# Five last turns of a transformer block written out by hand: one order of pieces for all engines

## The chip, the cores and the metric

The kernel runs on one core of a Trainium2 chip (trn2). Its engines are PE (TensorE, matmul), DVE (VectorE), ACT (ScalarE), POOL (GpSimd) and SP (SyncE, which here only issues DMAs). Each runs its own list of instructions in order, and they meet at semaphores. The metric is the time of one execution on the device in microseconds (us).

## What is computed

The reference is one block with modulated layer norms on x of shape 4 x 1024 x 128 (fp32): a causal nearest-neighbour gate, then a mixture of 8 experts of which each token takes one.

```python
sa, ca, ga, sb, cb, gb = (silu(c) @ wmod) split in six, per batch
# |ga| and |gb| are raised to at least 0.25, sign kept
h = layernorm(x) * (1 + ca) + sa
out = gelu(h); out_norm = out / |out|
seq_sim[t] = max over s < t of out_norm[t] . out_norm[s]   # row 0: ema_sim
gate = 1 - alpha + alpha * exp(-tau * (w * seq_sim + (1 - w) * ema_sim))
x = x + ga * out * gate
h = layernorm(x) * (1 + cb) + sb
probs = softmax(h @ router_W + router_b); e = argmax(probs)
y = relu(h @ W1[e] + b1[e]) @ W2[e] + b2[e]
x = x + gb * probs[e] * y
```

## The kernel before

**First stage.** The 4096 tokens are eight units u of 512 tokens (four tiles of 128). A unit goes through a turn: norm, GELU, similarities to all earlier tokens of its batch (sims on PE into PSUM, nearest on DVE takes the row maximum), the gate (gated on PE, familiarity on DVE, novelty on ACT), residual on DVE, stats2 on DVE, a power -0.5 on POOL (rstd2_of, line 393), normed2 on ACT, turn_xn2 on PE (line 1070), h2T_out on ACT, turn_h2 on PE, and the router. Four loops over m, one for each of PE, DVE, ACT and POOL, put the steps of neighbouring units side by side: run_at(m + 1, work) does the work of unit m + 1 in turn m. The router runs in groups (GROUPS): units 0 and 1, units 2 and 3, then units 4, 5, 6 and 7 alone; router on PE (lines 1124 and 1129), router_a and router_b on DVE, rank on PE, place on DVE gives each token its row in a DRAM buffer, sorted by expert. POOL scatters a unit's rows there, four indirect DMAs of 128 rows (line 474, scatter). row_gates puts gate and token number into the rows, for units 0 to 3 on POOL, for 4 to 7 on ACT.

**Second stage.** Each expert's rows fill whole tiles of 128, 39 at most (TILES). A table holds expert and row for each. The first eight tiles (EARLY) are known after four units, from early_table_a to early_table_e; the rest after all units: counts (a matmul at line 1212 on PE), table_a and table_b on DVE (lines 985 to 1008). SP loads a tile's rows (load, line 342) into one of six slots; the load of a second round waits on t_fin, the count of finished outputs. Ahead of the late tiles SP also writes eight tiles of zero rows, one behind each expert's last row (line 357, the pads; their places come from table_a). A tile is a turn (transpose, line 1152), a first layer (four matmuls, line 1161), a second layer (four matmuls, line 1169, whose weights lie at an address from a register) on PE; a weight copy, a PSUM copy and a relu (lines 619, 621, 626) on ACT; a bias (line 877) and four output operations (lines 883 to 889) on DVE; an indirect store on POOL (line 505). tile_step(i, j, expert) does, on each engine, the turn of a tile n, the first layer of n - 1 and the second layer of n - 2. Steps 0 to 7 are early steps placed between the turns and behind them; late_steps is a loop of five passes with six steps each and three steps more. At the head of each pass PE, DVE and ACT each read eight expert numbers into registers (window, lines 288 to 296; the read is at line 293).

**Order around the change.** SP: loads of tiles 0 to 5 once the early table is there and units 0 to 3 are scattered, then the pads, then tiles 6 and 7, then a wait for the table, for all scatters and all pads, then tile 8 on. DVE: early steps 0 and 1 in turn 8, then router and place of the last groups, table_a and table_b, early steps 2 to 7, the loop. PE: early step 0 in turn 6, step 1 in turn 7, counts, steps 2 to 7, the loop.

## Time and profile before

| | |
|---|---|
| median of 3 runs | 219.06 us (219.05 to 219.25) |
| profiled execution | 216.9 us, span 214.8 us |
| mean granted TensorE clock | 0.929 |
| busy share PE, DVE, ACT, POOL | 83%, 74%, 57%, 52% |
| second layer, L1169 x312 | 42.8 us busy, mean 281 ns |
| first layer, L1161 x312 | 42.7 us busy, mean 281 ns |
| similarities, L1097 x96 | 40.9 us busy, mean 546 ns |
| scatter, L474 x32 | 32.0 us busy, mean 999 ns |

The span is that of one profiled execution from its first to its last instruction. The share of an engine is an average over stages with different limits, so what a change is worth is read from the stage that it touches. Matmuls overlap, and their ends are modelled: the spacing of starts is the better measure. The granted clock is 1.00 at the upper level (2.4 GHz) and 0.50 at the lower (1.2 GHz).

### The profile page before, as it was taken

Reading aid. Unit: us, or ns where it says so; the run is one execution under the profiler, and the core shown is the slowest. Engines: PE = TensorE matmul, PEld = TensorE weight load, DVE = VectorE, ACT = ScalarE, POOL = GpSimd, SP = SyncE. Lnnn points to the kernel's source line nnn. Section 1 sums busy time; section 2 is a strip of 40 time slices with the busy share of each in tenths; the row PEclk is TensorE's granted clock in tenths of the full one; section 3 lists DMA queues with packets and bytes.
Section 4 is the critical chain, followed back from the end, with each engine's and each line's share of the span. In section 5 each row is a group of like instructions: output and inputs, shape, how many; then the busy total and the mean of one; then the engine's idle time right before and its main releaser. Section 6 shows DMA issues by size and latency. Waiting matters only on the chain.

```text
span 214.8 us, 4754 instructions
## 1 busy us (share of the span) xinstructions
PE 177.4 (83%) x1209; PEld 144.3 (67%) x1210; DVE 159.3 (74%) x636; ACT 122.1 (57%) x278; POOL 111.1 (52%) x146
## 2 busy tenths in 40 slices
PE   4997886899949999878965669998998989899920
PEld 1744545577635856656554569898998989899810
DVE  3588884989987978988773697788687868868730
ACT  2146618794767558736188616666665657666400
POOL 7438321432697727984517764454454544545350
PEclk9999999699996969997997579999999999999985
DMA  5999960000021201125702497544444444443000
GB/s 154 269 315 331 322 220 0 3 2 3 37 111 74 79 0 74 74 111 151 261 2 111 154 327 253 148 124 133 112 130 117 114 134 126 126 121 106 29 2 0
DMA packets 18505, 26.63 MB, mean 124 GB/s; under 512 B 3082, under 2 KB 14128, under 8 KB 18488
## 3 DMA queue, kind: packets, MB, share of 16 engines
q1 hardware_dynamic: 14272, 17.94, 28.6%
q0 software_dynamic: 3296, 8.46, 10.9%
q10 hardware_dynamic: 920, 0.03, 0.3%
q8 instruction: 7, 0.11, 0.2%
q14 instruction: 10, 0.08, 0.1%
HBM read 14.99 MB, written 11.89 MB: 125 GB/s over the span
## 4 chain that ended last, share of the span: by engine, by line
PE 40%; DVE 8%; issue 5%; ACT 4%; POOL 1%; POOLq 1%; DVEq 0%; ACTq 0%
PE banks L1169 16%; PE banks L1161 15%; PE banks L1097 3%; PE banks L1152 2%; ACT xn L532 1%; PE banks L1129 1%; PE banks L1078 1%; DVE scaled L728 1%; ACT h2T L588 1%; PE banks L1070 1%; ACT rows L611 1%; POOLq L72 1%; POOL rstd L393 0%; PE banks L1060 0%; DVE rows L754 0%
## 5 line engine op out<-in xcount | busy, mean ns | idle before, releaser
L505 POOL DMA_INDIRECT out_x<-ob,tok x39 | 38.4, 985 | 42.4 <-DVE ob L889 40.7
L1169 PE MATMUL banks<-w,hid 128*128 x312 | 42.8, 281 | 2.4 <-ACT hid L626 2.4
L1097 PE MATMUL banks<-outT 128*128 128x512 f32 (+3 forms) x96 | 40.9, 546 | 3.4 <-DVE mx L728 3.0
L1161 PE MATMUL banks<-h2s,w1s 128*128 128x128 f32 x312 | 42.7, 281 | 0.0
L626 ACT ACTIVATE hid<-hidb 128x512 f32<-128x512 f32 x39 | 24.6, 630 | 30.2 <-DVE hidb L877 30.0
L1169 PEld LDWEIGHTS banks<-w,hid 128*128 128x128 f32 x312 | 38.7, 195 | 3.0 <-issue 2.8
L1161 PEld LDWEIGHTS banks<-h2s,w1s 128*128 128x128 f32 x312 | 39.0, 197 | 0.4
L474 POOL DMA_INDIRECT expert_rows<-rows,pos x32 | 32.0, 999 | 10.4 <-issue 7.7
L877 DVE TENSOR_TENSOR hidb<-banks,b 128x512 f32<-128x512 f32 x39 | 26.9, 691 | 8.7 <-PE banks L1161 6.0
L728 DVE CUSTOM_DVE_ANT_0 scaled<-banks,rnb,rn 128x128 f32<-128x128 f32 (+7 forms) x32 | 25.8, 812 | 6.8 <-PE banks L1099 4.7
L393 POOL TENSOR_TENSOR rstd<-var,minus_half 128x4 f32<-128x4 f32 x16 | 18.6, 1163 | 18.8 <-DVE var L685 18.8
L1097 PEld LDWEIGHTS banks<-outT 128*128 128x128 f32 x96 | 17.4, 210 | 16.0 <-issue 10.1
L619 ACT ACTIVATE w1s<-w 128x512 f32 x39 | 24.0, 616 | 2.3 <-issue 2.3
L883 DVE TENSOR_TENSOR y<-banks,b 128x128 f32<-128x128 f32 x39 | 11.3, 291 | 8.9 <-PE banks L1169 8.5
L393 POOL TENSOR_TENSOR rn<-ssc,minus_half 128x4 f32<-128x4 f32 x8 | 8.3, 1034 | 15.2 <-DVE ssc L717 15.1
L532 ACT ACTIVATE xn<-rows,nbias,rstd 128x128 f32<-128x128 f32 x32 | 13.2, 482 | 5.1 <-DVE nbias L767 4.9
L1152 PE MATMUL banks<-ident,tb 128*128 128x128 f32 x39 | 11.3, 289 | 3.2 <-issue 3.2
L621 ACT ACTIVATE h2s<-banks 128x128 f32<-128x128 f32 x39 | 10.0, 258 | 4.4 <-PE banks L1152 4.4
L889 DVE TENSOR_TENSOR ob<-y,tb 128x128 f32<-128x128 f32 x39 | 11.4, 292 | 1.3
L571 ACT ACTIVATE rnb<-banks 128x512 f32<-128x512 f32 x8 | 4.8, 597 | 13.0 <-PE banks L1060 13.0
L887 DVE TENSOR_TENSOR y<-y,tb 128x128 f32<-128x128 f32 x39 | 11.4, 292 | 0.0
L552 ACT ACTIVATE hT<-banks,modT 128x512 f32<-128x512 f32 x8 | 6.2, 769 | 8.4 <-PE banks L1042 8.4
(183 smaller groups left out, 295.0 us busy)
## 6 DMA issues: line engine op xcount, KB each, us to landing
tb<-expert_rows SPq DMA_DIRECT2D x39, 194.0 KB, 2.4
x_all<-in_L_attn_x SPq DMA_DIRECT2D x8, 256.0 KB, 6.6
w<-in_L_ffn_W SPq DMA_DIRECT2D x1, 2048.0 KB, 11.8
expert_rows<-pad_row SPq DMA_DIRECT2D x8, 194.0 KB
expert_rows<-pad_row SPq DMA_DIRECT2D x1, 1358.0 KB, 9.8
out_x<-ob,tok POOLq DMA_INDIRECT x39, 2.2
b<-in_L_ffn_b SPq DMA_DIRECT2D x1, 512.0 KB, 15.9
expert_rows<-rows,pos POOLq DMA_INDIRECT x32, 2.7
```

Of the source, the lines that this page charges most:

```text
L393: pool.tensor_tensor(out, in_, minus_half[:, 0:in_.shape[1]], ALU.pow).then_inc(done, 1)
L474: pool.indirect_dma_start(rows_d[:, :], bass.IndirectOffsetOnAxis(ap=pos_ring[group_of(u)[0] % 3][:, at:at + 1], axis=0), rows_ring[u % RI ...
L505: pool.indirect_dma_start(out_rows, bass.IndirectOffsetOnAxis(ap=tok[slot][:, :], axis=0), ob[slot][:, :], None, bounds_check=last_row, oo ...
L532: ins = act.activation(out[:, at, :], src(t), ACT.Identity, bias=nbias[:, at:at + 1], scale=rstd[:, at:at + 1])
L619: act.activation(w1s[slot % 2][:, :], w1[:, bass.ds(expert(0) * F, F)], ACT.Copy).then_inc(S["t_w1s"], 1)
L626: act.activation(hid[slot % 2][:, :], hidb[slot % 2][:, :], ACT.Relu).then_inc(S["t_hidr"], 1)
L728: dve.tensor_tensor_reduce(scaled[t % 2][:, 0:n], p_sim[t % 2][:, 0:n], rnb2[u // 2 % 2][:, 0:n], rn[:, at:at + 1], LOW, ALU.mult, ALU.max ...
L877: dve.tensor_tensor(hidb[slot % 2][:, :].rearrange("p (c n) -> p c n", c=FC), p_hid[slot % 2].rearrange("p (c n) -> p c n", c=FC), bias, A ...
L1097: ins = pe.matmul(p_sim[t % 2][:, c:c + w], mine, outT[:, c:c + w], start=True, stop=not last)
L1152: pe.transpose(p_h2T[slot % 2], tb[slot][:, H2:H2 + D], ident[:, :]).then_inc(S["t_h2T"], 1)
L1161: ins = pe.matmul(p_hid[slot % 2][:, c * P:(c + 1) * P], w1s[slot % 2][:, c * P:(c + 1) * P], h2s[slot % 2][:, :], start=True, stop=True)
L1169: ins = pe.matmul(p_y[slot % 2], hid[slot % 2][:, c * P:(c + 1) * P], w2[:, bass.ds(expert(2) * (FC * D) + c * D, D)], start=(c == 0), sto ...
```

## The change

The loops over m end after turn 4 on all four engines, and from there each engine has a list written by hand, in which single pieces stand: one similarity tile, one scatter of 128 rows, one piece of a tile step. The pieces of a tile step are functions of their own (turn, first_layer, second_layer on PE; first_weights, turned, relu on ACT; hidden_bias, into_out on DVE), and the lists place those of tiles 0 to 7 between the steps of units 5 to 7; tile_turn(n), tile_first(n), tile_bias(n) and so on are these for an early tile n. The late table is cut into table_a to table_d with tile pieces between. norm2_here does unit 7's second norm on DVE, in place of bias2 and normed2. row_gates of unit 6 goes from ACT to POOL and those of units 4, 5 and 7 stay on ACT. SP loads tiles 6 and 7 ahead of the pads. On PE alone, on_demand=True lets the loop read its registers where the second layer first needs one, not at the head of the pass; early_values does the same for the early tiles on all engines.

```diff
+        def early_values(eng):
+
+            now = []
+
+            def value(n):
+                if not now:
+                    eng.wait_ge(S["table0_d"], 1)
+                    now.extend(window(eng, tile_exp, 0))
+                return now[n]
+            return value
+
+        def late_steps(eng, step, on_demand=False):
+
+            def values(i):
+
+                now = [] if on_demand else window(eng, tile_exp, i)
+
+                def value(at):
+                    if not now:
+                        now.extend(window(eng, tile_exp, i))
+                    return now[at]
+                return value
 
             eng.wait_ge(S["table_d"], 1)
             with eng.Fori(1, (TILES - 3) // SLOTS) as i:
-                now = window(eng, tile_exp, i)
+                now = values(i)
                 for j in range(SLOTS):
-                    step(i, j, lambda d: now[2 + j - d])
-            last = window(eng, tile_exp, (TILES - 3) // SLOTS)
+                    step(i, j, lambda d: now(2 + j - d))
+            last = values((TILES - 3) // SLOTS)
             for j in range(3):
-                step((TILES - 3) // SLOTS, j, lambda d: last[2 + j - d])
+                step((TILES - 3) // SLOTS, j, lambda d: last(2 + j - d))
...
+            for slot in range(EARLY - SLOTS):
+                load(1, slot, at[SLOTS:])
 
             sp.wait_ge(S["pad_at_d"], 1)
             _, pads = nc.values_load_multi_w_load_instructions(
@@ -355,8 +371,6 @@
                 skip_runtime_bounds_check_because="an expert has at most all tokens")
             for e in range(E):
                 sp.dma_start(rows_d[bass.ds(pads[e], P), :], pad_row[:, :]).then_inc(S["pads_out"], 16)
-            for slot in range(EARLY - SLOTS):
-                load(1, slot, at[SLOTS:])
...
-            for m in range(-1, HALVES + 4):
+            for m in range(-1, HALVES - 3):
 
                 run_at(m - 4, lambda u: scatter(u, range(H)))
                 run_at(m, norm_pow)
                 if m >= 0:
                     run_at(m + 2, rstd1_of)
-                run_at(m - 1, rstd2_of)
+                if m < HALVES - 4:
+                    run_at(m - 1, rstd2_of)
                 if m == 0:
                     for b in range(1, B):
                         turn_by_ga(b)
-                if m - 3 < HALVES // 2:
+                if m < HALVES - 4:
                     run_at(m - 3, row_gates)
+            row_gates(1)
+            rstd2_of(3)
+            rstd1_of(7)
+            norm_pow(5)
+            scatter(1, (0,))
+            rstd2_of(4)
+            row_gates(2)
+            row_gates(3)
+            scatter(2, (0,))
+            scatter(1, (1,))
+            norm_pow(6)
+            scatter(2, (1,))
+            rstd2_of(5)
+            scatter(1, (2,))
+            scatter(2, (2,))
+            scatter(1, (3,))
+            scatter(2, (3,))
+            scatter(3, (0,))
+            norm_pow(7)
+            scatter(3, (1,))
+            scatter(3, (2,))
+            scatter(3, (3,))
+            scatter(4, (0,))
+            rstd2_of(6)
+            scatter(5, (0,))
+            scatter(4, (1,))
+            scatter(4, (2,))
+            scatter(5, (1,))
+            rstd2_of(7)
+            scatter(5, (2,))
+            row_gates(6)
+            scatter(6, (0,))
...
+            novelty(4)
+            h2T_out(3)
...
+            novelty(6)
+            tile_w1(0)
+            row_gates(4)
+            norm_row(7)
+            router_exp(3)
+            row_gates(5)
+            h2_rows(5)
+            tile_h2(0)
+            normed2(6)
+            novelty(7)
+            tile_w1(1)
+            h2T_out(6)
+            tile_h2(1)
+            tile_w1(2)
+            h2_rows(6)
+            router_exp(4)
+            tile_relu(0)
+            tile_h2(2)
+            tile_w1(3)
+            h2T_out(7)
+            router_exp(5)
+            tile_relu(1)
+            tile_w1(4)
+            tile_h2(3)
+            tile_relu(2)
+            row_gates(7)
+            tile_w1(5)
+            tile_h2(4)
+            h2_rows(7)
+            tile_relu(3)
+            tile_h2(5)
+            tile_w1(6)
+            tile_w1(7)
+            tile_h2(6)
+            tile_relu(4)
+            tile_h2(7)
+            tile_relu(5)
+            tile_relu(6)
...
+            def norm2_here(u):
+
+                dve.wait_ge(S["pw2"], u + 1)
+                rows = rows_ring[u % RING]
+                for t in range(H):
+                    at = H * (u % 2) + t
+                    ins = dve.tensor_scalar(xn2[:, at, :], rows[:, t, X1:X1 + D], mv2[:, at, 0:1], rstd2[:, at:at + 1],
+                                            ALU.subtract, ALU.mult)
+                ins.then_inc(S["xn2_d"], 1)
...
+            bias1(7)
+            gelu_in(6)
+            router_a(1)
+            nearest(5, 0)
...
+            early_table_e()
+            place(2)
+            nearest(6, 2)
+            nearest(6, 3)
+            familiarity(6)
+            norm_clamp(7)
+            residual(6)
+            stats2(6)
+            nearest(7, 0)
+            router_a(3)
+            nearest(7, 1)
+            router_b(3)
+            nearest(7, 2)
+            bias2(6)
+            place(3)
+            nearest(7, 3)
+            familiarity(7)
+            residual(7)
+            stats2(7)
+            router_a(4)
+            dve.wait_ge(S["ld_b"], 16)
+            dve.wait_ge(S["b1_ok"], 1)
+            tile_bias(0)
+            norm2_here(7)
+            router_b(4)
+            place(4)
+            tile_bias(1)
+            tile_out(0)
+            router_a(5)
+            tile_bias(2)
+            router_b(5)
+            place(5)
+            tile_bias(3)
             table_a()
+            tile_bias(4)
             table_b()
-            for n in range(2, EARLY):
-                early(n)
+            tile_out(1)
+            table_c()
+            tile_bias(5)
+            table_d()
+            tile_out(2)
+            tile_out(3)
+            tile_bias(6)
+            tile_out(4)
+            tile_out(5)
...
+                    which = expert(2)
+                    second_layer(n, slot, which)
...
+            def counts():
+
+                pe.wait_ge(S["pl_d"], len(GROUPS))
+                pe.wait_ge(S["hots_d"], len(GROUPS))
+                pe.matmul(p_count, ones_h[:, :], hot_sum[:, :], start=True, stop=True).then_inc(S["cnt_d"], 1)
...
+            sims(7, (0,))
+            turn_h2(5)
+            norm_spread(7)
+            router(3)
+            sims(7, (1,))
+            sims(7, (2,))
+            rank(3)
+            sims(7, (3,))
+            pe.wait_ge(S["rnb_d"], HALVES)
+            tile_turn(0)
+            gated(7)
+            turn_xn2(6)
+            pe.wait_ge(S["ld_w1"], 16)
+            pe.wait_ge(S["ld_w2"], 16)
+            pe.wait_ge(S["mx_d"], H * HALVES)
+            tile_first(0)
+            router(4)
+            pe.wait_ge(S["x1_d"], HALVES)
+            tile_turn(1)
+            turn_h2(6)
+            tile_turn(2)
+            tile_first(1)
+            rank(4)
+            turn_xn2(7)
+            tile_second(0)
+            router(5)
+            tile_turn(3)
+            tile_first(2)
+            rank(5)
+            tile_turn(4)
+            tile_first(3)
+            turn_h2(7)
+            counts()
+            tile_turn(5)
+            tile_second(1)
+            tile_first(4)
+            tile_turn(6)
+            tile_first(5)
+            tile_second(2)
+            tile_first(6)
+            tile_turn(7)
+            tile_second(3)
+            tile_second(4)
+            tile_second(5)
+            late_steps(pe, tile_step, on_demand=True)
```

## Rows read from the trace of the kernel before

**Rows 1.** Busy time by stretch: stretch, length, PE PEld DVE ACT POOL, clock, DMA.

```profile
138.00:204.00 66.00, 63.18 (x543) 61.54 (x543) 50.93 (x160) 41.75 (x95) 31.10 (x32) 1.00 0.41 116
```

**Rows 2.** The chain that ended last, 127 to 138: start us, us, what.

```profile
127.47 0.60 DVE hidb L877
...
128.10 0.64 ACT hid L626
...
128.87 1.15 PE banks L1169 x8
...
137.96 0.33 PE banks L1152
```

**Rows 3.** POOL's timeline, 95 to 112.

```profile
95.15 0.96 POOL L474 DMA_INDIRECT expert_rows<-rows,pos  x1 [0.30 <-issue]
...
96.15 1.04 POOL L393 TENSOR_TENSOR rn<-ssc,minus_half 128x4 f32<-128x4 f32 x1
...
111.77 1.04 POOL L393 TENSOR_TENSOR rstd<-var,minus_half 128x4 f32<-128x4 f32 x1 [6.24 <-DVE var L685]
```

**Rows 4.** Tile loads, line 342: issue us and landing, first two, then all.

```profile
L342 SPq DMA_DIRECT2D tb<-expert_rows x2: 348/363/378, 98.3 to 98.9; - x2
DMA to landing us min/median/max: 3.3/3.3/3.3
...
DMA to landing us min/median/max: 2.2/2.4/4.1
```

**Rows 5.** PE's timeline, 106 to 122.

```profile
106.27 0.28 PE L1152 MATMUL banks<-ident,tb 128*128 128x128 f32 x1
...
114.74 0.66 PE L1070 MATMUL banks<-ident,xn 128*128 128x128 f32 x4 [1.60 <-ACT xn L532]
...
117.46 1.85 PE L1129 MATMUL banks<-rw,h2T 128*128 128x8 f32 x8
...
121.78 0.17 PE L1212 MATMUL banks<-hot_sum,ones_h 128*128 128x8 bf16 x1 [0.95 <-DVE hot_sum L812]
```

**Rows 6.** DVE's timeline, 109 to 114.

```profile
109.04 1.13 DVE L754 SCALAR_TENSOR_TENSOR rows<-banks,gate,x_all 128x128 f32<-128x128 f32 x4 [0.87 <-ACT gate L578]
...
113.96 0.69 DVE L877 TENSOR_TENSOR hidb<-banks,b 128x512 f32<-128x512 f32 x1 [0.95 <-issue]
```

**Rows 7.** DVE's timeline, the table and one output step.

```profile
121.98 0.15 DVE L985 COPY cnt<-banks 1x8 f32<-1x8 f32 x1 [0.36 <-PE banks L1212]
...
125.08 0.55 DVE L1000 TENSOR_TENSOR past_n<-past,beside 1x384 f32<-1x384 f32 x1
...
128.62 0.29 DVE L889 TENSOR_TENSOR ob<-y,tb 128x128 f32<-128x128 f32 x1
```

**Rows 8.** Busy time by stretch, two short stretches, columns as in rows 1.

```profile
112.00:116.00 4.00, 1.67 (x17) 1.14 (x15) 2.33 (x13) 2.44 (x6) 3.19 (x4) 1.00 0.18 66
...
116.00:117.00 1.00, 0.74 (x4) 0.74 (x5) 0.00 (x0) 1.00 (x5) 0.69 (x2) 0.50 0.36 134
```

**Rows 9.** SP's queue, issues merged, start us, us, what.

```profile
123.18 5.79 SPq L357 DMA_DIRECT2D expert_rows<-pad_row  x8
```

**Rows 10.** PE's timeline at one loop edge: start us, us, what.

```profile
147.73 0.27 PE L1152 MATMUL banks<-ident,tb 128*128 128x128 f32 x1
...
148.73 1.06 PE L1169 MATMUL banks<-w,hid 128*128 x8
...
150.45 0.33 PE L1152 MATMUL banks<-ident,tb 128*128 128x128 f32 x1 [0.66 <-issue]
...
151.65 1.06 PE L1169 MATMUL banks<-w,hid 128*128 x8
```

**Rows 11.** Register reads, line 293, at the edge of rows 10.

```profile
L293 PEldq TENSOR_LOAD <-tile_exp x1: 599/599/599, 149.6 to 149.6; - x1
L293 DVEq TENSOR_LOAD <-tile_exp x1: 604/604/604, 151.0 to 151.0; - x1
```

**Rows 12.** DVE's timeline at the same edge.

```profile
151.96 0.69 DVE L877 TENSOR_TENSOR hidb<-banks,b 128x512 f32<-128x512 f32 x1 [1.07 <-PE banks L1161]
```

More of the change, by code:

```diff
@@ new lines, in _ @@
+            bias1(7)
+            gelu_in(6)
+            router_a(1)
+            nearest(5, 0)
+            bias2(4)
+            router_b(1)
+            nearest(5, 1)
+            place(1)
+            gelu_out(6)
+            nearest(5, 2)
+            nearest(5, 3)
+            familiarity(5)
+            norm_clamp(6)
+            residual(5)
+            stats2(5)
+            router_a(2)
+            gelu_in(7)
+            early_table_a()
+            nearest(6, 0)
+            early_table_b()
@@ L1167, in tile_step, with tile_turn @@
[L1167 to L1171 removed]
+                    which = expert(2)
+                    second_layer(n, slot, which)
+            early = early_values(pe)
+            def tile_turn(n):
+                turn(n, n % SLOTS, n // SLOTS)
@@ L1181, in _ @@
             keep_busy(6)
-            for m in range(-1, HALVES + 1):
+            for m in range(-1, HALVES - 3):
                 run_at(m, gated)
```

253 lines of the change are left out of this document (146 added, 107 removed).

## The prediction

> **What bounds the kernel now.** I read the busy time by stretch first, then the chain of work that ended last, then the timelines of PE, DVE, POOL and SP. From 138 us to the end of the tiles PE is busy 63.2 of 66.0 us at the full clock [rows 1]: every tile costs it one turn, one first layer and one second layer, and nothing else is late. From 72 to 138 us no engine is full. There the chain jumps between DVE, ACT, POOL and PE, and the work from unit 7 to the late table (nearest, residual, statistics, router, rank, counts, table) is one long dependence. So a gain can come from two places only: the edges of the PE loop, and the moment at which tile 8, the first tile of the loop, is turned. That turn stands at 137.96 us now [rows 2], and the 31 tiles from there cost PE the same in both kernels. My forecast is therefore: the shift of that turn, plus what the clock does there, minus what the loop edges give back.
>
> **The turn of tile 8, first half: up to unit 7's residual.** I walked the new lists by hand with the durations of the trace, each engine in its order, each wait at its latest releaser. POOL's list puts rstd1 of unit 7 ahead of the scatter of unit 1, so POOL stands still for some 6 us near 66 to 72 us (an estimate: it waits for a statistic of DVE), and its scatters are that much later. Behind norm_pow of unit 7 there still stand three scatters of unit 3. That pow runs at 96.15 us for 1.04 us now [rows 3]; in the new DVE list its input comes 0.75 us earlier by my walk. A scatter is 0.96 us and 0.30 us of issue ahead of it [rows 3], so the last of unit 3 starts at 95.4 + 1.04 + 0.30 + 2 x 1.26 = about 99.2 us, against 95.15 us now [rows 3]. SP's first tile load was issued at 98.3 us, 3.15 us after that scatter, and landed in 3.3 us [rows 4]: tile 0 is there at 99.2 + 3.15 + 3.3 = 105.65 us. PE's new list has the turn of tile 0 ahead of the gated matmuls of unit 7, as the old one has at 106.27 us [rows 5], where the turn waited for nothing. So the earlier end of the similarity work is mostly lost on this load: the gain is 106.27 - 105.65 = 0.6 us, and the residual of unit 7 starts at 108.4 instead of 109.04 us [rows 6].
>
> **Second half: from the residual to the counts.** Residual to POOL's last rstd is 111.77 - 109.04 = 2.73 us [rows 3, 6], so that pow ends at 108.4 + 2.73 + 1.04 = 112.2 us. The removed bias2 and normed2 of unit 7 (ACT) give way to norm2_here on DVE, four instructions, estimated at 0.29 us each, the 128x128 operation of [rows 7]. But DVE's list has router_a(4) and the first tile bias ahead of it, and that bias begins with DVE's register read. The read now costs an idle 0.95 us ahead of a bias at 113.96 us [rows 6]; there it lies beside work off the chain, in the new list it lies on it. router_a(4) ends near 112.05 us (estimate); with 0.95 + 0.60 for the bias [rows 2] and 4 x 0.29 the normed rows are ready at 114.75 us, and the turn of unit 7 starts at 114.85 us against 114.74 us [rows 5]. The 0.6 us are spent. From that turn to the counts it is 121.78 - 114.74 = 7.04 us now [rows 5]. In the new list PE's turn_h2 of unit 7 leaves this path, but PE's register read and the second layer of tile 0 stand ahead of the last router, and two first layers and turn_h2 ahead of the counts; DVE has one more bias between router_a and place. The unknown is the clock: the router ran at 0.50 granted clock, 1.85 us [rows 5, 8], after a stretch in which PE was busy 1.67 of 4.0 us [rows 8]. If the new filling keeps the upper level (2.4 GHz), I get counts at 121.8 us, no change; if PE stays at the lower level (1.2 GHz) for all of it, 124.2 us. I take 122.8 us, plus 1.0 us, nearer the first because more matmuls lie in there.
>
> **Moves with one answer.** row_gates of unit 6 goes from ACT to POOL, about 1 us of POOL work ahead of unit 6's scatters: nothing, since the pads and not the last scatters end last at tile 8; without that cover it costs its 1 us. The new wait of PE on unit 7's residual ahead of the turn of tile 1 holds the pieces behind it, but the router just ahead waits for the same: nothing.
>
> **From the counts to tile 8: SP.** Here the change moves a queue. SP now issues the loads of tiles 6 and 7 ahead of the eight pad stores, and the load of tile 7 waits until DVE has finished the output of tile 1. So the pads, which need only the counts, wait for that output, and behind the pads stand the wait for their landing and the load of tile 8. DVE's list from the counts to that output: counts to the third part of the table 125.08 - 121.78 = 3.30 us (parts one and two) [rows 5, 7], one bias 0.60 us [rows 2], one output 128.91 - 128.07 = 0.84 us from the end of a bias [rows 2, 7]: 4.75 us, so 127.55 us. Then the load of tile 7 and the read of the pad positions, 123.18 - 121.98 = 1.2 us at most from the table's first step [rows 7, 9]; eight pad issues 5.79 us [rows 9]; the last pad's landing and the load of tile 8, 2.4 us each [rows 4], less the 0.4 us that the last issue and its landing overlap (an estimate). Sum 1.2 + 5.79 + 2.4 + 2.4 - 0.4 = 11.4 us, tile 8 at 138.95 us, that is plus 1.0 us. The table's third and fourth parts (127.47 - 125.08 = 2.4 us [rows 2, 7]) are ready before the pads are out; that the table is cut in four costs nothing, the pads cover it. Bounds: counts at 121.3 to 124.2 us give minus 0.5 to plus 2.4 us.
>
> **The clock at the restart.** PE has done the second layer of tile 5 by about 133 us, so it stands idle some 6 us ahead of tile 8. The trace shows the clock at 0.50 after 2.3 idle us of 4 [rows 8]. I count one tile at half rate: a step of 1.00 us (turn and first layer, 147.73 to 148.73 [rows 10]) plus a second layer of 0.89 us (estimate from the same spacing) takes 1.89 us more; a tenth of that I leave to waits on DVE, plus 1.7 us. Bounds 0 (the clock holds) and 3.5 us (two tiles).
>
> **The PE registers.** At a loop edge PE is idle 0.66 us, and turn plus first layer then take 151.65 - 150.45 = 1.20 us instead of 1.00 us [rows 10]; with the 0.17 us by which pieces otherwise overlap that is 1.03 us, and five edges (the entry lies under the wait for tile 8) make 5.2 us: the ceiling. But DVE reads its own registers at the same edge, from 151.0 us for 0.60 us [rows 11], and that stays as it is. The next bias starts at 151.96 us, behind PE [rows 12]; without PE's gap it could start at about 151.75 us (0.15 us behind the read, an estimate), no earlier. From a bias to its second layer the chain takes 128.87 - 127.47 = 1.40 us [rows 2], with the start of the bias some 1.5 us, so the second layer after next comes at 153.25 us where it came at 151.65 + 1.89 = 153.54 us [rows 10]: 0.3 us an edge. Four back edges give 1.2 us, the exit nothing. Bounds 0 and 5.2 us. PE's own read (0.60 us [rows 11]) moves under the first layer.
>
 In the trace the read began at 149.6 us while PE's last matmul ended at 149.79 us [rows 10, 11], so at the edge the sequencer led by little.
>
> **Sum.** 1.0 + 1.7 - 1.2 = plus 1.5 us. The profiled execution took 216.9 us, 2.1 us above its span of 214.8 us, and 2.2 us under the median of the runs shown, 219.06 us. I make the sum against the profiled one, 216.9 + 1.5 = 218.4 us, and carry the difference to the median: 220.6 us, slower by 0.7%.
>
> **The rivals.** (a) Faster: the counts come early. If the new filling keeps the clock up and the counts start at 120.5 us, tile 8 is turned at 136.7 us, 1.3 us before now; with 1.2 us of edges and a cold restart halved to 0.5 us the time is 217.0 us. It decides at counts near 121 us. For it: PE's 2.3 idle us of 4 on the old path [rows 8], which the tile pieces fill. Against: the load of tile 0 and the pads. (b) Faster by the loop: the read is hidden whole and DVE's read is hidden too, 5.2 us against the same plus 2.7 us: 216.6 us. Against it stands [rows 11]. (c) No change: the shift of tile 8 is nil and the cold restart eats the edges: 219.0 us. It includes that the read on demand does nothing because the second layer waits for it as the turn did. (d) Slower still: half clock through the router and the pads in one queue with the last scatters, counts at 124.2 us: plus 2.4 + 1.7 - 1.2 + 0.5 = 222.5 us.
>
> **How the numbers follow.** Forecast (slower, 219.6 to 221.8 us) 0.42, (a) 0.25, (b) 0.10, (c) 0.13, (d) 0.10. A change of 0.2% is about what a measurement of this kernel can tell from none. Faster 0.35, same 0.13, slower 0.52. Cases of both signs hold most of the chance, so the range reaches from just under (b), 216.2 us, to 223.2 us for the far end of (d).
>
> **What would show it.** Right: in the new trace PE idle for several us ahead of the first turn of the loop, the pads issued after the load of tile 7, the clock at 0.50 behind it, and PE's gap at the back edges moved from the turn to the second layer. Wrong: tile 8 turned before 137 us, pads landing before PE runs out of early tiles, or edges at which PE does not stop at all.

## The result: slower, by more than forecast

| | before | after |
|---|---|---|
| median of the runs, us | 219.15 (10 runs, 216.2 to 220.6) | 223.37 (10 runs, 221.0 to 224.9) |
| ratio, 95% interval | | 1.022 (1.016 to 1.028) |
| profiled execution / its span, us | 216.9 / 214.8 | 225.9 / 223.5 |

The change costs 4.2 us in the medians, where plus 1.5 us was forecast. The profiled execution of before is one of its shorter ones and that of after one of its longer ones, so the two traces stand 9.0 us apart, and stages are compared below over several traces. The ratio, here and in the table of experiments, is taken over the runs in the faster of two states alone and the medians over all runs, so the two need not agree.

The timeline of the kernel after (start us, us, engine, line, operation; in brackets the idle time ahead of it and what ended it); PE is TensorE, DVE VectorE, ACT ScalarE, POOL GpSimd, SPq the queue of SyncE:

```profile
107.66 0.30 PE L1367 MATMUL banks<-ident,tb 128*128 128x128 f32 x1 [0.44 <-DMA tb<-expert_rows]
...
110.63 1.13 DVE L886 SCALAR_TENSOR_TENSOR rows<-banks,gate,x_all 128x128 f32<-128x128 f32 x4 [1.19 <-ACT gate L635]
...
116.99 0.66 PE L1286 MATMUL banks<-ident,xn 128*128 128x128 f32 x4 [1.94 <-DVE xn L1045]
...
119.17 1.86 PE L1345 MATMUL banks<-rw,h2T 128*128 128x8 f32 x8
...
126.75 0.21 PE L1414 MATMUL banks<-hot_sum,ones_h 128*128 128x8 bf16 x1
...
132.90 0.29 DVE L1021 TENSOR_TENSOR ob<-y,tb 128x128 f32<-128x128 f32 x1
...
133.35 0.33 SPq L356 DMA_DIRECT2D tb<-expert_rows  x1
134.67 4.16 SPq L373 DMA_DIRECT2D expert_rows<-pad_row  x8
...
135.98 0.45 PE L1367 MATMUL banks<-ident,tb 128*128 128x128 f32 x1 [2.72 <-DMA tb<-expert_rows]
136.22 4.45 PE L1384 MATMUL banks<-w,hid 128*128 x24
...
142.14 1.96 SPq L356 DMA_DIRECT2D tb<-expert_rows  x4
...
144.89 0.47 PE L1367 MATMUL banks<-ident,tb 128*128 128x128 f32 x1 [4.22 <-DMA tb<-expert_rows]
145.15 2.01 PE L1375 MATMUL banks<-h2s,w1s 128*128 128x128 f32 x8
146.96 1.92 PE L1384 MATMUL banks<-w,hid 128*128 x8
...
162.43 1.15 PE L1384 MATMUL banks<-w,hid 128*128 x8 [0.38 <-ACT hid L687]
...
174.90 1.15 PE L1384 MATMUL banks<-w,hid 128*128 x8 [0.53 <-ACT hid L687]
```

Read it against [rows 5 to 7, 9, 10]. The last residual (L886) stands at 110.63 us, 109.04 before; the counts (L1414) at 126.75, 121.78 before; tile 8 is turned at 144.89, 137.96 before [rows 2]. Between counts and tile 8 lies the queue the prediction walked: tile_out(1) ends at 133.19, tile 7's load leaves SP at 133.35, only then come the eight pads, and tile 8's load leaves at 142.14. At the loop's edges PE no longer stops at its turn but at a second layer, for the hidden layer of ACT. The busy time by stretch, columns as in rows 1:

```profile
118.00:126.00 8.00, 7.43 (x43) 7.10 (x44) 4.42 (x20) 3.85 (x11) 5.79 (x8) 0.56 0.37 131
...
144.00:148.00 4.00, 3.11 (x14) 3.10 (x15) 0.68 (x1) 0.28 (x1) 0.01 (x1) 0.50 0.60 195
```

Granted clock 0.56 on the way to the counts and 0.50 (1.2 GHz) behind the turn of tile 8. The waits of SP, 120 to 146 us (total, times, longest):

```profile
SPq L356 <- DVE ob L1021: 24.6, 2, 12.5
```

Those are the loads of tiles 6 and 7, waiting for tiles 0 and 1 to be put out. The chain behind the second layer at 174.90 us:

```profile
172.36 0.73 DVEq L293 
...
173.41 0.70 DVE hidb L1008
...
174.13 0.64 ACT hid L687
...
174.90 1.15 PE banks L1384 x8
```

DVE's register read (DVEq L293), bias, relu, second layer: the read is on the chain at every edge. In the kernel before, the chain at an edge runs through PE's own stop [rows 10], with DVE's read beside it [rows 11].

### The profile page after: what moved, and what is told of

The parts are those of the page before. It is cut to its first block, busy times and chain, and to the rows that moved or that the text cites. A ratio compares the mean times of both kernels' runs of the same rounds, so it can differ in the third digit from the quotient of the medians.

```text
span 223.5 us, 4788 instructions
## 1 busy us (share of the span) xinstructions
PE 185.2 (83%) x1209; PEld 152.1 (68%) x1210; DVE 158.9 (71%) x639; ACT 120.1 (54%) x269; POOL 111.0 (50%) x148
## 4 chain that ended last, share of the span: by engine, by line
PE 28%; issue 8%; DVE 7%; POOL 6%; DMA 5%; ACT 3%; DVEq 3%; SPq 2%; POOLq 1%; ACTq 0%
PE banks L1384 13%; PE banks L1375 12%; POOL expert_rows L489 4%; DMA tb<-expert_rows 2%; DVE hidb L1008 2%; DVEq L293 2%; PE banks L1367 2%; ACT hid L687 1%; SPq L373 1%; DMA expert_rows<-pad_row 1%; DMA expert_rows<-rows,pos 1%; POOL rn L407 1%; DVE y L1015 1%; DVE y L1019 1%; PE banks L1345 1%
## 5 line engine op out<-in xcount | busy, mean ns | idle before, releaser
L1384 PE MATMUL banks<-w,hid 128*128 x312 | 45.3, 293 | 3.0 <-ACT hid L687 2.7
L1375 PE MATMUL banks<-h2s,w1s 128*128 128x128 f32 x312 | 45.1, 291 | 0.7 <-ACT w1s L675 0.6
L1384 PEld LDWEIGHTS banks<-w,hid 128*128 128x128 f32 x312 | 40.9, 205 | 4.5 <-issue 4.3
L1375 PEld LDWEIGHTS banks<-h2s,w1s 128*128 128x128 f32 x312 | 41.2, 206 | 1.6 <-ACT w1s L675 1.1
L1313 PEld LDWEIGHTS banks<-outT 128*128 128x128 f32 x96 | 17.6, 213 | 16.2 <-issue 9.8
L407 POOL TENSOR_TENSOR rstd<-var,minus_half 128x4 f32<-128x4 f32 x16 | 17.5, 1092 | 15.6 <-DVE var L817 15.6
L1367 PE MATMUL banks<-ident,tb 128*128 128x128 f32 x39 | 11.9, 306 | 7.4 <-DMA tb<-expert_rows 7.4
L589 ACT ACTIVATE xn<-rows,nbias,rstd 128x128 f32<-128x128 f32 x28 | 11.5, 481 | 2.1 <-DVE nbias L899 2.1
L1021 DVE TENSOR_TENSOR ob<-y,tb 128x128 f32<-128x128 f32 x39 | 11.4, 292 | 1.3
L1267 PEld LDWEIGHTS banks<-ones,sqo 128*128 128x128 f32 x64 | 9.5, 226 | 3.5 <-ACT sqo L621 2.8
L1367 PEld LDWEIGHTS banks<-ident,tb 128*128 128x128 f32 x39 | 6.1, 157 | 8.4 <-issue 5.4
```

The costliest lines, as they stand in the source:

```text
L407: pool.tensor_tensor(out, in_, minus_half[:, 0:in_.shape[1]], ALU.pow).then_inc(done, 1)
L1313: ins = pe.matmul(p_sim[t % 2][:, c:c + w], mine, outT[:, c:c + w], start=True, stop=not last)
L1367: pe.transpose(p_h2T[slot % 2], tb[slot][:, H2:H2 + D], ident[:, :]).then_inc(S["t_h2T"], 1)
L1375: ins = pe.matmul(p_hid[slot % 2][:, c * P:(c + 1) * P], w1s[slot % 2][:, c * P:(c + 1) * P], h2s[slot % 2][:, :], start=True, stop=True)
L1384: ins = pe.matmul(p_y[slot % 2], hid[slot % 2][:, c * P:(c + 1) * P], w2[:, bass.ds(which * (FC * D) + c * D, D)], start=(c == 0), stop=(c ...
```

## The experiments

Medians of the runs and the ratio to the kernel before (its median in the same calls was 218.6 to 219.5 us):

| run | base | median us | ratio, 95% interval |
|---|---|---|---|
| e1 pads ahead of load 7 | after | 220.69 | 1.016 (1.004 to 1.027) |
| f2 e1, turn 7 later | after | 220.22 | 1.006 (1.001 to 1.010) |
| e4 filler at the restart | after | 221.74 | 1.023 (1.015 to 1.030) |
| e2 PE registers alone | before | 218.76 | 1.002 (0.992 to 1.012) |
| e3 e2, DVE reads once | before | 216.14 | 0.988 (0.970 to 1.006) |
| f1 e2, DVE reads ahead | before | 220.52 | 1.007 (1.002 to 1.012) |
| g2 e2, one value a read | before | 223.76 | 1.029 (1.016 to 1.040) |
| f4 filler ahead of the counts | after | 225.80 | none; runs 219.8 to 227.2 |
| g1 four position buffers | after | 223.86 | 1.035 (1.025 to 1.046) |
| k1 gated(7) ahead of turn 0 | after | 224.60 | 1.029 (1.020 to 1.038) |
| f3 f2, DVE reads ahead | after | 218.46 | 0.998 (0.994 to 1.002) |
| g3 f2, g1 and g2 | after | 222.65 | 1.030 (1.020 to 1.040) |
| h1 f3, mended | after | 215.71 | 0.992 (0.988 to 0.997) |
| k2 h1 and k1 | after | 216.70 | 0.991 (0.984 to 0.998) |

### Behind the counts: SP's queue

e1 moves the pads ahead of tile 7's load.

```diff
-            for slot in range(EARLY - SLOTS):
-                load(1, slot, at[SLOTS:])
+            load(1, 0, at[SLOTS:])
...
             for e in range(E):
                 sp.dma_start(rows_d[bass.ds(pads[e], P), :], pad_row[:, :]).then_inc(S["pads_out"], 16)
+            load(1, 1, at[SLOTS:])
```

> The changed kernel, with the eight pad writes of SP put between the loads of tiles 6 and 7 instead of behind tile 7's. My theory: tile 7's load waits for the end of tile_out(1) (133.2 us), so pads queued behind it start at 134.7 and the load of tile 8 leaves only at 142.1. With the pads ahead of it they run from about 127.5 to 133.3, inside SP's wait, and tile 8's load leaves when the table is done (136.4) and SP has read it: turn of tile 8 at about 140 instead of 144.9, and PE never stops for long, so most of the 1.7 us of the cold restart goes as well: 217 to 219 us. Rival: the late counts and VectorE's order set tile 8 whatever SP does; then tile 8 is turned within 1 us of 144.9 and the time stays at 223 us.

The timeline of e1:

```profile
125.01 0.21 PE L1414 MATMUL banks<-hot_sum,ones_h 128*128 128x8 bf16 x1
...
126.35 4.84 SPq L372 DMA_DIRECT2D expert_rows<-pad_row  x8
131.38 17.91 SPq L356 DMA_DIRECT2D tb<-expert_rows  x8
...
136.13 0.47 PE L1367 MATMUL banks<-ident,tb 128*128 128x128 f32 x1 [4.78 <-DMA tb<-expert_rows]
136.40 4.81 PE L1384 MATMUL banks<-w,hid 128*128 x24
...
141.04 0.27 PE L1367 MATMUL banks<-ident,tb 128*128 128x128 f32 x1
```

From counts to the turn of tile 8 it takes 141.04 - 125.01 = 16.0 us instead of 144.89 - 126.75 = 18.1, and the turn waits for nothing; the next tile is turned at 142.94, 1.90 us later, so the restart is warm. Medians: 2.7 us less than after, and 220.69 us where 217 to 219 were expected. The intervals of the two ratios overlap, so the gain of the whole is not firm, but the trace moves where the theory says. The pads now sit in the same queue ahead of tile 7, whose load takes 136.13 - 131.38 = 4.75 us, with PE's ready second layers behind its turn. f2 puts the turn behind two of them:

```diff
-            tile_turn(7)
             tile_second(3)
             tile_second(4)
+            tile_turn(7)
             tile_second(5)
```

> The changed kernel with the pads ahead of tile 7's load, as measured at 220.7 us, and TensorE's turn of tile 7 moved behind the second layers of tiles 3 and 4. Theory: the turn waits 4.8 us for tile 7's load (131.4 to 136.1) with two second layers that could run queued behind it; in the new order they run inside that wait, tile 2's output and so the load of tile 8 come earlier, and tile 8 is turned at 138 to 139 instead of 141.0: 218 to 219 us. Rival: tile 8's load (behind the pads' landing and the table) lands at 140 to 141 whatever TensorE does: 220.7 us, with an idle TensorE in front of the turn.

220.22 us and a turn of tile 8 at 140.45 us: neither the 138 to 139 nor, in the trace, a wait for tile 8. Tile 4's second layer waited 2.41 us for DVE, which had tile 2's output behind two parts of the table, so DVE's order took the place of PE's.

e4 leaves the changed kernel and fills PE's idle time at the restart.

```diff
+            pe.wait_ge(S["h2r_d"], HALVES)
+            for _ in range(16):
+                pe.matmul(banks[:, 1, :], ones_h[:, :], ones_h[:, :].unsqueeze(1).to_broadcast([P, H, P]), start=True, stop=True)
             late_steps(pe, tile_step, on_demand=True)
```

> The changed kernel, with 16 matmuls of 512 columns into an unused place on TensorE between its last early second layer and the turn of tile 8, which fill most of its 4.2 us of idle time at 140.7 to 144.9. Theory: the granted clock stays at its upper level through the first two layers behind the turn, which took 2.01 and 1.92 us at the lower one against 1.1 and 1.1 at the upper: 1.7 us less, 221.7 us. Rival: the clock falls or the filler itself delays the turn of tile 8: 223 us or up to 2 us more.

Its timeline:

```profile
138.08 3.62 PE L1507 MATMUL banks<-ones_h 128*128 128x512 bf16 x16
143.07 0.33 PE L1367 MATMUL banks<-ident,tb 128*128 128x128 f32 x1 [1.37 <-DMA tb<-expert_rows]
143.34 1.13 PE L1375 MATMUL banks<-h2s,w1s 128*128 128x128 f32 x8
144.33 1.15 PE L1384 MATMUL banks<-w,hid 128*128 x8
```

First and second layer take 1.13 and 1.15 us instead of 2.01 and 1.92: 1.65 us. By the spacing of the turns of tiles 8 and 9 it is 3.77 us in after and 2.25 here, 1.5 us. So much is shown. For the whole it is less clear: the median fell by 1.6 us, but the ratio to before did not (1.023 against 1.022).

### The edges of the loop

e2 is the kernel before with nothing but PE's registers on demand.

```diff
-            late_steps(pe, tile_step)
+            late_steps(pe, tile_step, on_demand=True)
...
                     n, slot, _ = tile_at(i, j, 2)
+                    which = expert(2)
                     pe.wait_ge(S["t_hidr"], n + 1)
```

> The kernel before, with nothing of the change but TensorE's registers: read where the second layer first wants them instead of at the top of a step. My prediction's term: 0.3 us at each of four edges, 1.2 us in all, 218.0 us. Theory after the trace of the changed kernel: nothing, because the steps there last 12.37 to 12.47 us as before (12.41 to 12.46) and VectorE reads its own registers at the same edge; 219.1 us within 0.3. Rival (TensorE's own queue is what stands at the edge): the whole TensorE gap of about 1 us at each edge goes, 215 us.

Its timeline:

```profile
148.63 0.33 PE L1162 MATMUL banks<-ident,tb 128*128 128x128 f32 x1
...
152.37 1.15 PE L1180 MATMUL banks<-w,hid 128*128 x8 [0.37 <-ACT hid L636]
...
160.96 0.31 PE L1162 MATMUL banks<-ident,tb 128*128 128x128 f32 x1
```

Six tiles take 12.33 us here, then 12.47, 12.43 and 12.43; before they take 12.35, 12.48 and 12.44 (turns at 150.45 [rows 10], 162.80, 175.28 and 187.72). The stop moved from the turn to the second layer and lost nothing of its size in sum. e3 also has DVE read once, so it leaves out the right biases of later tiles:

```diff
+            if once:
+                kept = values(1)
             with eng.Fori(1, (TILES - 3) // SLOTS) as i:
-                now = values(i)
+                now = kept if once else values(i)
```

> As the run before it (the kernel before, TensorE's registers read where they are wanted), and VectorE reads its registers once ahead of the late steps and never again, so the biases of later tiles are those of the wrong experts: all the work is done, with some wrong operands. Theory (VectorE's read of 0.60 us, ahead of the hidden bias, is what stands at an edge): steps of 11.5 to 12.0 us instead of 12.4, and 2 to 4 us less than the kernel before, 215 to 217 us. Rival (something else, such as ScalarE's read or the rhythm of the whole step, sets its length): steps of 12.4 us, 219 us.

```profile
150.21 0.33 PE L1164 MATMUL banks<-ident,tb 128*128 128x128 f32 x1
...
161.91 0.33 PE L1164 MATMUL banks<-ident,tb 128*128 128x128 f32 x1
...
173.66 0.32 PE L1164 MATMUL banks<-ident,tb 128*128 128x128 f32 x1
```

In this timeline six tiles take 11.70 and 11.75 us: 0.7 us an edge is DVE's read. The median fell by 2.6 us against e2 and 3.0 against before, with wide intervals; the step's length is the firm part. f1 keeps the right operands and reads ahead, 16 values at a time, with DVE's steps written out:

```diff
+                row = []
+                for at in range(WINDOW, (last + 1) * WINDOW, 2 * WINDOW):
+                    _, some = nc.values_load_multi_w_load_instructions(
+                        tile_exp[0:1, at:at + 2 * WINDOW], engines=[eng.engine], min_val=0, max_val=E - 1,
...
+                    row.extend(some)
+                for i in range(1, last + 1):
+                    for j in range(SLOTS if i < last else 3):
+                        step(i, j, lambda d: row[WINDOW * (i - 1) + 2 + j - d])
```

> The kernel before, TensorE's registers read where they are wanted, VectorE's late steps written out with all its registers read ahead of them, in three reads of 16 values instead of six of 8 at the edges; nothing of the result is given up. Theory (VectorE's read of 0.60 us stands at each edge): steps of six tiles of 11.7 us instead of 12.4, as where the read was left out, less two more reads of 0.6 us at the start of the late steps: 2 to 3 us less than the kernel before, 216 to 217 us. Rival (the longer instruction stream of VectorE costs what the reads cost): 219 us.

The steps do last 11.7 us (turns at 150.29, 162.01, 173.69). But the reads, with DVE's chain:

```profile
137.01 0.92 DVEq L322
...
137.97 1.10 DVEq L322
...
139.10 1.15 DVEq L322
```

stand 3.2 us in front of a hidden bias, PE waits 3.06 us for it and then runs a tile at the lower clock: what the edges gave is spent at once. This trace is of f1's shortest run (215.88 us; the longest took 224.3), and why its median is above before isn't shown. g2 reads one value for each tile instead:

```diff
+                    if single:
+                        if at not in one:
+                            _, (one[at],) = nc.values_load_multi_w_load_instructions(
...
+                                tile_exp[0:1, bass.ds(i * WINDOW + at, 1)], engines=[eng.engine], min_val=0, max_val=E - 1,
...
+                        return one[at]
```

> The kernel before, TensorE's registers read where they are wanted, and VectorE and ScalarE reading one value of the table where a tile first wants it instead of eight at the top of each step of six tiles. The reads measured so far took 0.60 to 0.73 us for eight values and 0.92 to 1.15 us for sixteen, so about 0.16 us for one (an estimate, from a straight line through them), and VectorE is idle for 0.20 us in each tile. Theory: the edges go and nothing comes in their place, steps of 11.4 to 11.8 us instead of 12.4, 215.5 to 217 us. Rival: a read of one value costs nearly what eight cost, 0.5 us in every tile, and a step lasts 13 us or more: 222 us and up.

The rival held. Reads of one line (minimum, median, maximum ns):

```profile
L314 DVEq TENSOR_LOAD <-tile_exp x38: 300/309/431, 140.6 to 209.3; - x38
```

0.31 us, not 0.16, in each tile, and a step of six tiles of 13.3 us.

### Ahead of the counts

The code is the same up to the counts in five traces of each order (before, e2, e3, f1, g2; after, e1, e4, f2, f3); middle value and extremes:

| | before's order | hand-laid order |
|---|---|---|
| last residual, us | 107.6 (106.6 to 109.0) | 110.6 (108.6 to 113.7) |
| from there to the counts | 13.3 (12.7 to 14.5) | 16.1 (13.3 to 16.4) |
| counts | 120.8 (119.9 to 122.1) | 125.2 (124.9 to 126.9) |

Four of the five traces on the left are of runs 2.1 to 4.6 us below the median of their kernel (g2's 0.5); those on the right lie from 0.2 below to 2.5 us above it. So the table makes the gap between the orders larger than the medians do.

f4 fills PE's idle time ahead of turn_xn2(7):

```diff
             rank(4)
+            for _ in range(8):
+                pe.matmul(banks[:, 5, :], ones_h[:, :], ones_h[:, :].unsqueeze(1).to_broadcast([P, H, P]), start=True, stop=True)
             turn_xn2(7)
```

> The changed kernel with eight matmuls of 512 columns into an unused place on TensorE ahead of the last transposes of xn2, in TensorE's idle time of 1.94 us at 115 to 117. Theory: the granted clock, which was at its lower level from 118.9 to 129, stays at its upper level; the counts come 13.3 us behind the last residual instead of 16.1, as in the run of the changed kernel in which the clock did not fall there, and the whole is about 3 us shorter: 220 to 221 us. Rival: what PE did earlier decides and the clock falls all the same, or falls a little later: 223 us or more.

The clock stayed up to 126 us, but so it did without filler in e4, f2 and f3; that the filler held it isn't shown. And the counts still came 127.02 - 111.56 = 15.5 us behind the residual, and the median rose. DVE's timeline in f4 tells why:

```profile
123.34 0.18 DVE L937 TENSOR_REDUCE posf<-placed 128x4 f32<-128x32 f32 x1
126.63 0.17 DVE L942 CAST pos<-posf 128x4 int32<-128x4 f32 x1 [3.10 <-DMA expert_rows<-rows,pos]
126.71 0.16 DVE L944 TENSOR_TENSOR hot_sum<-hot_sum,hot_new 128x8 bf16<-128x8 bf16 x1
```

The positions of unit 7 wait for unit 4's last scatter to land, and the sum that the counts need stands behind them. g1 gives them a buffer of their own:

```diff
-        pos_ring = [sb(f"pos{i}", [P, NT], i32) for i in range(3)]
+        pos_ring = [sb(f"pos{i}", [P, NT], i32) for i in range(4)]
...
-                if g >= 3:
-                    for u in GROUPS[g - 3][0]:
+                if g >= 4:
+                    for u in GROUPS[g - 4][0]:
```

> The changed kernel with four buffers for the scatter's positions instead of three, so that the positions of unit 7 wait for the scatters of units 2 and 3 and not for those of unit 4. Theory: the counts have two limits behind the last residual. With the clock at its upper level they waited for VectorE, which stood 0.9 to 3.1 us at the positions until unit 4's last scatter had landed (13.3 to 16.2 us from residual to counts); the hand-laid order issues that scatter behind row_gates(6) and scatter(6, 0). Without that wait the counts come 12.5 to 13 us behind the residual where the clock stays up, and 16 us where it falls (TensorE is then the later one); over runs of both kinds 0.5 to 2 us less, 221.5 to 223 us. Rival: the positions never set the end, and the time stays at 223.4 us.

The wait is gone and the counts came at 124.15 us, 14.0 us behind the residual, but the time is the same as after's. In g1's timeline

```profile
124.15 0.17 PE L1414 MATMUL banks<-hot_sum,ones_h 128*128 128x8 bf16 x1
...
130.68 6.28 SPq L373 DMA_DIRECT2D expert_rows<-pad_row  x8
...
143.21 0.47 PE L1367 MATMUL banks<-ident,tb 128*128 128x128 f32 x1 [5.57 <-DMA tb<-expert_rows]
```

the eight pads take 6.28 us instead of 4.16; POOL issued scatters until 132.5 us beside them. From the end of tile_out(1) to the turn of tile 8 it is 13.8 us instead of 11.7, which takes 2.1 us back. That the scatters are what slows the pads was not tried, and the traces don't settle it: with no scatter beside them the pads took 4.16 us (after) and 4.00 (f4), but 5.28 in e4, where one scatter was left at their start, and 4.92 in f3, where scatters ran beside all of them.

k1 exchanges two of PE's pieces:

```diff
-            tile_turn(0)
             gated(7)
+            tile_turn(0)
```

> The changed kernel with one pair exchanged on TensorE: gated(7) ahead of the turn of tile 0, as in the kernel before. In all nine traces of the hand-laid order the turn waited 0.38 to 2.50 us for tile 0's load, with gated(7), and so the last residual 2.97 us behind the turn, queued behind it. Theory: the residual follows the end of sims(7) by 2.9 us instead of 3.4 to 5.5; where the clock did not fall at 90 us it comes at 106 to 108 us, as in the kernel before. The counts move with it, and the whole gains 0.5 to 2 us: 221.5 to 223 us. Rival: the residual comes earlier but the whole does not, because tile 7's load, the pads and their landing take up what was gained: 223.4 us.

224.60 us, and the residual no earlier:

```profile
108.67 1.11 PE L1329 MATMUL banks<-turn_ga,outT 128*128 128x130 f32 x8
109.62 0.27 PE L1367 MATMUL banks<-ident,tb 128*128 128x128 f32 x1
109.93 0.28 ACT L681 ACTIVATE h2s<-banks 128x128 f32<-128x128 f32 x1 [0.99 <-PE banks L1367]
110.28 1.65 ACT L589 ACTIVATE xn<-rows,nbias,rstd 128x128 f32<-128x128 f32 x4
...
112.14 0.39 ACT L635 ACTIVATE gate<-nov,scal 128x4 f32<-128x4 f32 x1
...
112.57 1.12 DVE L886 SCALAR_TENSOR_TENSOR rows<-banks,gate,x_all 128x128 f32<-128x128 f32 x4 [2.00 <-ACT gate L635]
```

My theory had the wrong engine, and its expectation is wrong on the kernel before, where the turn of tile 0 stands ahead of the gated matmuls too. It is ACT's order: the copy of tile 0 (h2s) and normed2(6) (xn) stand ahead of unit 7's gate, so the residual follows the turn of tile 0 by 2.95 us wherever PE has its gated matmuls; after shows 110.63 - 107.66 = 2.97, and the kernel before, with the same order on ACT, 109.04 - 106.27 = 2.77 [rows 5, 6]. In after that order itself costs little: familiarity was done at 109.44 us and ACT took it up at 109.89; in k1 it waited from 110.56 to 111.83. What delays tile 0, its load (0.44 us of wait in after) and the work of PE ahead of it, delays the residual through ACT.

No run brought the counts back to 120.8 us; the earliest are g1's, at 124.15. So for this stretch the clock and ACT's path are read from traces, and no experiment shows that they are the whole cause.

### Together

f3 is f2 with f1's reads ahead.

> As the run before it, with VectorE's registers read ahead as well. Theory: steps of 11.7 us instead of 12.4 over four full steps and the last, and the three reads lie in VectorE's idle time ahead of tile 8's hidden bias: 3 us less than the run before it, 215 to 216 us, which is below both kernels. Rival: the reads stand ahead of tile 8 and the gain is under 2 us.

218.46 us, 1.8 us less than f2, not 3. In its chain the reads stood in front of tile 8's hidden bias from 142.92 to 146.13 us. g3 is f2 with g1's buffer and g2's single reads.

> The changed kernel with all that has helped so far: the pads ahead of tile 7's load, tile 7's turn behind the second layers of tiles 3 and 4, four buffers for the positions, and single reads on VectorE and ScalarE. Theory: the turn of tile 8 about 15 us behind the counts and counts at 12.5 to 16 us behind the residual as before it, then steps of 11.4 to 11.8 us: 215 to 217 us, below both kernels. Rival: the single reads cost more than the edges, 220 us or more.

222.65 us, the rival. h1 goes on from f3, with g1's buffer:

```diff
+            row = read_ahead(dve)
             tile_out(5)
-            late_steps(dve, tile_step)
+            late_steps(dve, tile_step, row=row)
...
-            tile_h2(7)
             tile_relu(5)
+            tile_h2(7)
...
-            tile_turn(7)
             tile_second(5)
+            tile_turn(7)
+            pe.wait_ge(S["h2r_d"], HALVES)
+            for _ in range(10):
+                pe.matmul(banks[:, 1, :], ones_h[:, :], ones_h[:, :].unsqueeze(1).to_broadcast([P, H, P]), start=True, stop=True)
```

> The changed kernel with pads ahead of tile 7's load, four buffers for the positions and VectorE's registers read ahead in three reads of 16 values. New against the run that stood at 218.5 us (its trace: VectorE idle 138.3 to 142.0, then 3.1 us of reads in front of tile 8's hidden bias at 146.35; TensorE turned tile 8 at 142.09 and ran at the lower clock to 148): the reads stand ahead of tile_out(5), in that idle time; ScalarE's relu(5) and TensorE's second layers of tiles 3 to 5 stand ahead of the work on tile 7; and ten filler matmuls follow the turn of tile 7. Theory: the reads cost nothing any more (the first layer of tile 8 then sets its hidden bias, 2.3 us earlier) and the restart runs at the upper clock (1.7 us, as the filler gave before): 214 to 216 us, below both kernels. Rival: tile 8's load, which waits for the pads' landing, sets everything behind it, and what is saved ahead is waited for there: 218 us or more.

215.71 us, ratio 0.992 (0.988 to 0.997): below before, and 7.7 us below after in the medians. Its timeline:

```profile
139.27 0.29 DVE L1032 TENSOR_TENSOR y<-banks,b 128x128 f32<-128x128 f32 x1 [3.51 <-issue]
...
140.36 0.33 PE L1385 MATMUL banks<-ident,tb 128*128 128x128 f32 x1 [0.95 <-DMA tb<-expert_rows]
...
141.87 0.69 DVE L1025 TENSOR_TENSOR hidb<-banks,b 128x512 f32<-128x512 f32 x1 [1.65 <-PE banks L1393]
```

The reads lie in the 3.51 us ahead of tile 5's output, the bias of tile 8 waits for PE, and tile 9 is turned 2.22 us behind tile 8. From the turn of tile 8 to the end of the span it is 73.4 us; 76.8 before, 78.6 after. As h1 changes several pieces at once, its 2.8 us against f3 are not divided among them. The 0.95 us that PE still waits for tile 8 lead back to POOL: in h1's chain

```profile
131.78 5.38 DMA expert_rows<-rows,pos
```

the last scatter, 131.78 us, lands at 137.16, and only then does tile 8's load leave (137.81); SP waits 0.9 us for it behind the pads. With the pads this early the last scatters do end last at tile 8. k2 is h1 with k1's exchange.

> The same exchange in the version that stood at 215.7 us, where the pads already stand ahead of tile 7's load. Theory: with that order the earlier residual is passed on to the turn of tile 8: 0.5 to 2 us less, 214 to 215 us. Rival: the scatters of unit 7 on GpSimd and the pads' landing set tile 8 there, and the time stays at 215.7 us within 0.5.

No gain (216.70 us), with the residual again on ACT's path. An ACT order with the copy of tile 0 behind unit 7's gate was not tried.

## Why the prediction was right in sign and wrong in size

| step | forecast | profile after |
|---|---|---|
| last residual | 108.4 | 110.63 |
| residual to counts | 14.4 | 16.12 |
| counts to the end of tile_out(1) | 4.75 | 6.44 |
| from there to the turn of tile 8 | 11.4 | 11.70 |
| turn of tile 8 (137.96 before) | 138.95 | 144.89 |
| cold restart | +1.7 | +1.65 |
| loop edges, in all | -1.2 | 0 |

The step that failed is the shift of tile 8's turn: plus 1.0 us in the sum, 144.89 - 137.96 = 6.9 us in the profiles. Against the forecast 2.2 us were lost up to the residual, 1.7 from there to the counts, 1.7 on DVE behind them and 0.3 on SP; and the 1.2 us taken off for the loop's edges did not come. These parts are those of the two profiles, which stand further apart (9.0 us) than the medians (4.2).

The four signs named for it all appeared (PE idle ahead of tile 8, pads behind tile 7's load, clock 0.50 behind the turn, PE's stop at the second layer); signs of a mechanism say nothing of its size.

- **First half, wrong.** "The residual of unit 7 starts at 108.4": middle value 110.6. The load of tile 0 was seen as the limit, and it did come last, but by 0.44 us only: the similarity work, taken to end earlier, ended at 107.22 us, where it was 106.43 before. Both go with the clock: it was at its lower level (0.50) from 90 to 98 us in after, unit 7's norm on POOL ran at 97.81 instead of 95.4, and tile 0 came 2.0 us later than forecast. Over all traces of the new order the residual stands at 108.6 to 110.1 us where that stretch had a clock of 1.00 (e1, f2, g1, g3) and at 110.3 to 113.7 where it had 0.50 to 0.62 (after, e4, f3, f4, h1, k1, k2). e1's 108.57 us is on the forecast; but the kernel before stood at 107.6 in the middle, so even that is no gain of 0.6 us: the trace that the forecast was reckoned from was the latest of five.
- **Second half, wrong in size.** 14.4 us were taken, "nearer the first because more matmuls lie in there". The lower clock's end of its range, 124.2 - 108.4 = 15.8 us, was sized about right; the choice between the clocks failed: in after it was 0.56 on that way, more matmuls or not. The five traces of the table show two limits: 16.1 and 16.4 us where the clock was down (after, e1), 13.3 where it was up and the positions waited under 1 us (e4, f3), 16.2 where it was up and they waited 2.73 us (f2). That wait was missed, though in after itself the positions waited for nothing, so there the clock is the term. The list puts unit 4's last scatter behind row_gates(6), a move that was costed at nothing "since the pads and not the last scatters end last at tile 8"; the cover looked for was at the wrong end (and in h1, with the pads early, it was gone there too).
- **Counts to tile 8, half right.** SP's walk holds in sum, 11.4 forecast and 11.70 measured, and e1 shows that the order matters; but the sum is close by luck. The pads took 4.16 us instead of 5.79, while from their end to tile 8's load it was 142.14 - 138.83 = 3.3 us instead of 2.0, and two terms of the walk were 0.3 us short. DVE's part ahead of it was short by 1.7 us: the bias of tile 4 waited 1.34 us for a first layer at the lower clock. In e4, at the upper clock, the same stretch took 130.34 - 124.94 = 5.4 us, so some 0.65 us of the miss are not the clock's.
- **The table in four parts, right.** It was ready at 136.37 us, 5.8 us ahead of tile 8's load. Only once the pads stood ahead (f2) did it cost something.
- **The clock at the restart, right:** 1.7 against 1.65 us, and e4 gave it back. PE stood idle for 4.22 us there and not some 6, as it had already waited 2.72 us for tile 7.
- **The PE registers, wrong.** The bound of DVE's read was seen and the rest overrated: the bias was put at 0.2 us earlier without PE's gap. DVE reads behind its own last output, and PE's turn is not in that chain, so the edge gains nothing (e2) and DVE's read is worth 0.7 us (e3). PE's own read did go under the first layer (159.0 us in after, behind the turn at 158.65), as said, so the ceiling of 5.2 us fell to DVE, not to PE's queue.
- **The rivals.** Slower still (d), given 0.10, is nearest: 223.4 us by the median instead of 222.5, counts at 125.2 in the middle instead of 124.2. Its half clock stood on the way to the counts in two of five traces only, and it counted on 1.2 us from the edges. The 0.2% that the prediction took as what can be told from no change was too small: ten runs of the kernel before spread over 2%.

The Trainium skill, TensorE: Matmul & The Clock Gate, Part 1 on the clock gate, says that the gate's window runs freely and does not start with the kernel, so that the moment of a change differs from run to run. These traces differ as well, by more than a moment: with the same order on PE the clock from 118 to 126 us was 0.56 in after, 0.50 in e1, 0.98 in f2 and 1.00 in e4. That the window is the reason isn't shown, as PE's waits ahead of it differ too; what decides it in one run stays open.

## What to carry to other kernels

A list laid by hand is only as good as each queue's first wait: whatever stands behind a load that waits for a buffer (here eight stores that needed only the counts) waits as well. Before moving one engine's register reads, find the engine whose read lies on the dependence around the loop (here DVE, e3); put reads into idle time ahead of a wait, as in h1. Ask for every buffer whose release an order delays, not only who ends last.

## What was not expected of the hardware

- A register read of DVE lasts 0.31 us for one value (g2, median), 0.70 for eight (after, 0.60 to 0.85) and 1.15 for sixteen (f1, 1.10 to 1.20). The Trainium skill, Runtime: NRT & Kernel Launch, Instruction fetch mechanics, gives a register load about 200 ns for each register even in bulk; these, from an on-chip table, take 0.06 us for each further value, (0.70 - 0.31) / 7 and (1.15 - 0.70) / 8, and the measurement decides here.
- The same eight pad stores of 194 KB each took SP from 4.0 us (f4) to 6.3 us (g1) to issue.
